# Values carried over the borders of four runs: applied by VectorE to each gathered group, or laid out by ScalarE ahead and joined

### Which function is being tuned?

```python
# layer 1
msg = relu(x[src] + edge_attr @ We + be)
aggr = segment_sum(msg, dst)
h = x + aggr
h = relu(h @ W1 + b1) @ W2 + b2          # then batch norm, relu
# layer 2, twice
msg = x[src] @ W_msg + edge_attr @ W_edge
agg = segment_max(msg, dst)
out = leaky_relu(agg + x @ W_root + b)
```

### What does the change do?

VectorE's 21 instructions a group go. ScalarE writes, for each of the three carried rows, a piece of 128x672 that holds it scaled by `span` (or shifted by `shut`) for each node, one group ahead, with 21 activations on 128x96. VectorE joins the three pieces into `cand` (two buffers) with two instructions on 128x672, and the gathered `agg` is joined with `cand` in one. In the first stage X is added to `cand` too, ahead of the gather's end.

```diff
-        def add_carried(e, agg, carried, it, v_carry):
+        def spread_carried(e, it, total, carried, piece, s_carried, v_cand, a_piece):
+            if it == 0:
+                e.wait_ge(s_carried, 16)
+            after(e, v_cand, 2 * it)
             for j in range(3):
-                after(e, v_carry, 3 * it + j)
                 for g in range(G):
                     q = it * G + g
-                    ins = e.scalar_tensor_tensor(agg[:, g, :], carried[:, j, :], span[:, j, q:q + 1], agg[:, g, :], ALU.mult, ALU.add)
-                ins.then_inc(v_carry, 1)
-            e.wait_ge(v_carry, 3 * it + 3)
+                    if total:
+                        ins = e.activation(piece[j][:, g, :], carried[:, j, :], ACT.Copy, scale=span[:, j, q:q + 1])
+                    else:
+                        ins = e.activation(piece[j][:, g, :], carried[:, j, :], ACT.Identity, bias=shut[:, j, q:q + 1])
+            ins.then_inc(a_piece, 1)
...
+        def join_carried(e, it, op, piece, cand, a_piece, v_cand):
+            e.wait_ge(a_piece, it + 1)
+            e.tensor_tensor(cand[it % 2][:, :, :], piece[0][:, :, :], piece[1][:, :, :], op).then_inc(v_cand, 1)
+            e.wait_ge(v_cand, 2 * it + 1)
+            e.tensor_tensor(cand[it % 2][:, :, :], cand[it % 2][:, :, :], piece[2][:, :, :], op).then_inc(v_cand, 1)
...
 # n3, vector
+                    def with_own(it):
+                        join_carried(e, it, ALU.add, piece, cand, a_piece, v_carry)
+                        e.wait_ge(v_carry, 2 * it + 2)
+                        e.tensor_tensor(cand[it % 2][:, :, :], cand[it % 2][:, :, :], X[:, tiles_of(it), :], ALU.add).then_inc(v_own, 1)
...
-                        add_carried(e, agg[it % 2], carried, it, v_carry)
+                        e.wait_ge(v_carry, 2 * it + 2)
                         after(e, t_tr, it - 1)
-                        e.tensor_tensor(h[it % 2][:, :, :], agg[it % 2][:, :, :], X[:, tiles_of(it), :], ALU.add).then_inc(v_h, 1)
+                        e.tensor_tensor(h[it % 2][:, :, :], agg[it % 2][:, :, :], cand[it % 2][:, :, :], ALU.add).then_inc(v_h, 1)
+                        if it + 1 < NG:
+                            with_own(it + 1)
...
 # n3, scalar (n4 alike, with False)
+                    spread_carried(e, 0, True, carried, piece, s_carried, v_carry, a_piece)
                     for it in range(NG):
+                        if it + 1 < NG:
+                            spread_carried(e, it + 1, True, carried, piece, s_carried, v_carry, a_piece)
                         e.wait_ge(t_tr, it + 1)
...
 # n4, vector
-                        raise_carried(e, agg[i], carried, it, v_carry)
+                        e.wait_ge(v_carry, 2 * it + 2)
                         after(e, v_conv, it - 1)
-                        e.tensor_tensor(both[i][:, :, :], agg[i][:, :, :], R[:, tiles_of(it), :], ALU.add).then_inc(v_sum, 1)
+                        e.tensor_tensor(cand[i][:, :, :], agg[i][:, :, :], cand[i][:, :, :], ALU.max).then_inc(v_top, 1)
+                        e.wait_ge(v_top, it + 1)
+                        e.tensor_tensor(both[i][:, :, :], cand[i][:, :, :], R[:, tiles_of(it), :], ALU.add).then_inc(v_sum, 1)
...
                         e.scalar_tensor_tensor(conv[i][:, :, :], both[i][:, :, :], 0.01, both[i][:, :, :], ALU.mult, ALU.max).then_inc(v_conv, 1)
+                        if it + 1 < NG:
+                            join_carried(e, it + 1, ALU.max, piece, cand, a_piece, v_carry)
...
 # n6, vector
-                        raise_carried(e, agg, carried, it, v_carry)
-                        V.give(e.tensor_tensor(both[:, :, :], agg[:, :, :], R[:, tiles_of(it), :], ALU.add), "sum")
+                        e.wait_ge(v_carry, 2 * it + 2)
+                        e.tensor_tensor(cand[it % 2][:, :, :], agg[:, :, :], cand[it % 2][:, :, :], ALU.max).then_inc(v_top, 1)
+                        e.wait_ge(v_top, it + 1)
+                        V.give(e.tensor_tensor(both[:, :, :], cand[it % 2][:, :, :], R[:, tiles_of(it), :], ALU.add), "sum")
                         V.wait(e, "sum", it)
                         V.give(e.scalar_tensor_tensor(conv[:, :, :], both[:, :, :], 0.01, both[:, :, :], ALU.mult, ALU.max), "leaky")
+                        if it + 1 < NG:
+                            join_carried(e, it + 1, ALU.max, piece, cand, a_piece, v_carry)
                         V.wait(e, "leaky", it)
...
 # n6, scalar
                     def body(it):
+                        if it + 1 < NG:
+                            spread_carried(e, it + 1, False, carried, piece, s_carried, v_carry, a_piece)
                         act_std(e, A, V, it, s2)
```

More of the change, by code:

```diff
@@ L1224, in build @@
             carried, s_carried, v_carry = ph.sb("carried", [P, 3, D]), ph.sem("carried"), ph.sem("v_carry")
+            v_own = ph.sem("own")
+            piece, cand, a_piece = [ph.sb(f"piece{j}", [P, G, D]) for j in range(3)], [ph.sb(f"cand{i}", [P, G, D]) for i in range(2)], ph.sem("a_piece")
             t_tr, t_m1, t_m2 = ph.sem("t_tr"), ph.sem("t_m1"), ph.sem("t_m2")
@@ L1244, in _ @@
                     for it in range(NG):
+                        if it == 0:
+                            with_own(0)
+                        e.wait_ge(v_own, it + 1)
                         e.wait_ge(s_g[it % 2], got_before[it % 2] + 16 * G * (it // 2 + 1))
-                        if it == 0:
-                            e.wait_ge(s_carried, 16)
-                        add_carried(e, agg[it % 2], carried, it, v_carry)
+                        e.wait_ge(v_carry, 2 * it + 2)
                         after(e, t_tr, it - 1)
-                        e.tensor_tensor(h[it % 2][:, :, :], agg[it % 2][:, :, :], X[:, tiles_of(it), :], ALU.add).then_inc(v_h, 1)
+                        e.tensor_tensor(h[it % 2][:, :, :], agg[it % 2][:, :, :], cand[it % 2][:, :, :], ALU.add).then_inc(v_h, 1)
+                        if it + 1 < NG:
+                            with_own(it + 1)
                         if it > 1:
@@ L1424, in build @@
             carried, s_carried, v_carry = ph.sb("carried", [P, 3, D]), ph.sem("carried"), ph.sem("v_carry")
+            v_top = ph.sem("own")
+            piece, cand, a_piece = [ph.sb(f"piece{j}", [P, G, D]) for j in range(3)], [ph.sb(f"cand{i}", [P, G, D]) for i in range(2)], ph.sem("a_piece")
             t_tr, t_mm, a_xT, a_tab = ph.sem("t_tr"), ph.sem("t_m1"), ph.sem("a_hT"), ph.sem("a_std")
@@ L1432, in _ @@
                 def _(e):
+                    join_carried(e, 0, ALU.max, piece, cand, a_piece, v_carry)
                     for it in range(NG):
@@ L1462, in _ @@
                 def _(e):
+                    spread_carried(e, 0, False, carried, piece, s_carried, v_carry, a_piece)
                     for it in range(NG):
                         i = it % 2
+                        if it + 1 < NG:
+                            spread_carried(e, it + 1, False, carried, piece, s_carried, v_carry, a_piece)
                         e.wait_ge(t_tr, it + 1)
```

### What does the profiler show before the change?

The page is one execution under the profiler, slowest core; times in us unless marked ns, Lnnn a source line. Parts: engine busy times, 40 slices in busy tenths (PEclk is TensorE's granted clock), DMA queues, the critical chain, the costliest instruction groups (busy, mean ns, idle before and its releaser), DMA issues. The chain is left out here.

```text
span 11473.1 us, 90637 instructions
## 1 busy us (share of the span) xinstructions
PE 4732.1 (41%) x15916; PEld 2930.6 (26%) x15916; DVE 7029.0 (61%) x14989; ACT 1471.3 (13%) x3447; POOL 8113.0 (71%) x8558
## 2 busy tenths in 40 slices
PE   3176666663333333343333333333333224455453
PEld 3066565662101010121111111111111123333332
DVE  9966666666555555545555555555555655555555
ACT  3011111111111111110000000000000013333333
POOL 2177777776777777747777776777777667777776
PEclk8555555555555555555555555555555555555555
DMA  3177788774333333223333333333333312222222
GB/s 95 60 201 204 204 204 206 206 203 121 98 100 98 99 99 99 81 71 99 99 99 98 99 99 82 99 98 100 98 99 99 82 53 82 81 82 82 81 82 69
DMA packets 1236139, 1265.56 MB, mean 110 GB/s; under 512 B 508534, under 2 KB 1093481, under 8 KB 1235209
## 3 DMA queue, kind: packets, MB, share of 16 engines
q0 software_dynamic: 303968, 521.40, 18.7%
q1 hardware_dynamic: 813169, 636.36, 17.6%
q10 hardware_dynamic: 118432, 101.99, 3.5%
HBM read 830.45 MB, written 428.30 MB: 110 GB/s over the span
## 5 line engine op out<-in xcount | busy, mean ns | idle before, releaser
L820 POOL DMA_INDIRECT e_got<-kv_tab,dst_cols x1664 | 1585.8, 953 | 514.8 <-issue 508.9
L1094 POOL DMA_INDIRECT e2a_got<-x_tab,src_cols x1616 | 1524.7, 944 | 596.1 <-issue 596.1
L1737 POOL DMA_INDIRECT e_got<-h_tab,e_idx x1616 | 1528.8, 946 | 535.9 <-issue 455.9
L1094 POOL DMA_INDIRECT e2b_got<-x_tab,src_cols x1616 | 1524.8, 944 | 512.5 <-issue 512.5
L1094 POOL DMA_INDIRECT e_got<-x_tab,src_cols x1616 | 1524.7, 944 | 507.2 <-issue 507.2
L1102 PE MATMUL e_EA<-we_We,e_attr 128*128 128x384 f32 x808 | 659.2, 920 | 1434.6 <-DMA e_attr<-in_attr_S 739.0
L1102 PE MATMUL e2a_EA<-we_W_edge,e2a_attr 128*128 128x384 f32 x808 | 658.6, 919 | 1336.6 <-DVE e2a_emsg L1114 701.6
L1102 PE MATMUL e2b_EA<-we_W_edge,e2b_attr 128*128 128x384 f32 x808 | 658.0, 918 | 1335.9 <-DVE e2b_emsg L1114 693.3
L830 PE MATMUL e_Q<-e_window,e_pick 128*128 128x96 f32 x3328 | 785.1, 413 | 725.8 <-issue 463.2
L830 PEld LDWEIGHTS e_Q<-e_window,e_pick 128*128 128x128 f32 x3328 | 702.4, 312 | 832.0 <-issue 626.8
L1114 DVE TENSOR_TENSOR e_emsg<-e_EA,e_got 128x384 f32<-128x384 f32 x404 | 225.4, 558 | 852.5 <-issue 840.8
(11 more groups left out here) (347 smaller groups left out, 10160.7 us busy)
## 6 DMA issues: line engine op xcount, KB each, us to landing
scan_out<-e_out SPq DMA_DIRECT2D x416, 200.0 KB
e_window<-q_tab SPq DMA_DIRECT2D x1664, 48.0 KB
scan_out<-e_out SPq DMA_DIRECT2D x404, 196.0 KB
scan_out<-e_out SPq DMA_DIRECT2D x404, 192.0 KB
scan_out<-e2a_out SPq DMA_DIRECT2D x404, 192.0 KB
scan_out<-e2b_out SPq DMA_DIRECT2D x404, 192.0 KB
e_rel<-rel_row ACTq DMA_DIRECT2D x416, 128.0 KB
e_keep<-keep_row ACTq DMA_DIRECT2D x416, 100.0 KB
```

Source lines behind the costliest of these rows:

```text
L820: e.indirect_dma_start(got[u][:, k, :], None, kv_tab, bass.IndirectOffsetOnAxis(dst_c[:, c * K + k:c * K + k + 1], axis=0)).then_inc(s_g[u ...
L1094: e.indirect_dma_start(got[c % RG][:, k, :], None, x_tab, bass.IndirectOffsetOnAxis(src_cols[:, c * K + k:c * K + k + 1], axis=0)).then_in ...
L1737: e.indirect_dma_start(got[u][:, k, :], None, h_tab, bass.IndirectOffsetOnAxis(idx[u][:, k:k + 1], axis=0)).then_inc(s_g[u], 16)
```

### How long did it take before?

| | |
|---|---|
| Median of 3 runs | 11476.99 us (11469.61 to 11478.08) |
| Profiled execution | 11475.01 us, span 11473.1 us |
| PE busy | 4732.1 us (41%) |
| DVE busy | 7029.0 us (61%) |
| ACT busy | 1471.3 us (13%) |
| POOL busy | 8113.0 us (71%) |

### What was expected?

POOL's gathers set the pace in the first two stages before the change; ScalarE's 5.7 us of pieces then lengthens rounds. Net of gains, 3 + 2 + 7 = 12 us slower; predicted 11489 us, 11462 to 11512 us in 8 of 10 cases.

### Faster or slower?

The kernel needs nearly the same time, 0.13% more.

| | before | after |
|---|---|---|
| Median of 40 runs | 11472.78 us | 11487.27 us |
| Lowest to highest | 11467.41 to 11482.51 us | 11480.42 to 11496.95 us |
| Ratio, 95% interval | | 1.0013 (1.0008 to 1.0018) |
| Span of the profiled execution | 11473.1 us | 11490.6 us |
| First, second, third node stage | 168.7, 87.0, 189.2 us | 175.3, 87.6, 198.4 us |

A forecast was written before the change was run, and what follows sets the result against it.

The forecast's parts named there:

- the feared case: ScalarE's activations not overlapping: 0.36 us each, 7.5 us a group, 33 us on top over 18 rounds, 11522 us.
- The second stage's was put at 10.7 us: Second-stage round on ScalarE: 5.7 us of pieces plus 5.0 us from first copy to end of second, against 9.2.
- the third's at 21.9 us: Third-stage loop: 14.5 us to ACT's last copy, 5.7 us of pieces, 1.7 us of joining, against 20.8 us shown.
- the stretch from the leaky step to ScalarE's last copy: Third stage, first part of the loop that closes through VectorE's joining ahead of the layer norm: 14.5 us.
- 3, 2 and 7 us: Net slowdowns forecast for the first, second and third node stages, summing to 12 us slower, 0.1%.
- the gross gain: All three stages, were ScalarE's part free: removing VectorE's 21 instructions a group would save about 5 + 4 + 12 = 21 us.
- the tail: End of the third stage, claimed to gain 4.3 us, as would each of its first two rounds.
- if the pieces hid everywhere, 11456 us: Case where ScalarE's pieces overlap so well that they hide in all stages: 11456 us, still within 0.2%.

### Why was the prediction right, and where it was not?

**The main cause of the measured outcome** is the 21 activations a group that ScalarE runs in order, 5.67 us, ahead of its other work. With ScalarE's pieces left out from the second group on, all else kept, the three stages took 439.3 us instead of 461.3: the pieces cost 22.0 us. With every piece written twice the stages took 118.7 us more, 21 groups times 5.6 us: nothing of the work was hidden. With the same work moved behind ScalarE's copy of the transposes, where it otherwise waits for TensorE, and done two groups ahead, 18.5 of the 22.0 us were gone: it is mostly where the work stands in ScalarE's order that costs, not that it is done. Whether the place or the greater lead gave more, no run tells.

**The balance.** Taking VectorE's block away gains 15.3 us when neither pieces nor joins are in the way (429.6 us against 444.9 before). VectorE's joins on 128x672 take back 9.7 us, ScalarE's pieces 22.0 us (taken away one after the other, the pieces first; the first group's pieces and two groups' joins stayed). That is 16.4 us more, the difference of the stages; the whole kernel showed 14.5 us. The medians of the whole time, each against the kernel before on its chip, agree: 14.5 us slower as changed, 8.3 us faster without the pieces, 19.0 us faster without the joins too.

**The direction held, and so did the mechanism that it rested on; that the sum came so near is in part luck.** The forecast was 12 us slower, by a longer round of ScalarE in each stage; the measured 14.5 us lie near it. Behind it stood a gain of 21 us and so a price of 33 us. Measured were a gain of 15.3 us and a price of 31.7 us, 22.0 for the pieces and 9.7 for the joins. So the gain was put too high and the joins' price on GpSimd at nothing, and ScalarE's price so high that it covered most of both.

**ScalarE's price held.** Seven scaled copies of 1.97 us in the last node stage gave an estimate of 5.7 us for 21; they took 5.66 to 5.68 us, with a shift instead of a scale as well. The Trainium skill, "ScalarE: Activation LUTs", section "What ACT_TABLE_LOAD costs", gives about 280 ns and 0.833 ns an element for an activation with one per-partition operand and an overlap of 93 ns: by it an estimate of 360 ns each and 267 ns from one to the next. The trace agrees: 362 ns each, 270 ns from one to the next. So the feared case of instructions that do not overlap did not come.

**The rounds held.** The second stage's was put at 10.7 us and was 10.5; the third's at 21.9 us and was 21.1 to 21.6 from the fourth group on. The working of the latter was loose: the stretch from the leaky step to ScalarE's last copy, counted as 14.5 us, is 14.7 us to the start of that copy and 15.4 us to its end, and the leaky step itself, 0.9 us, lies outside of the loop, since the next join follows it. And it describes the later rounds alone. From the stage's start to the first scatter it took 46.9 us before and 52.8 us after, 5.9 of the stage's 9.2 us: the first two rounds were shorter, 27.6 us together instead of 33.5, and the third took 32.5 us instead of 20.8, since GpSimd stood 13.9 us, before 1.5, until VectorE had the first scores.

**The stages were off in size.** The forecast had 3, 2 and 7 us; measured were 6.6, 0.6 and 9.2 us. In the first, ScalarE's round was 10.8 us, and the steps behind the last group's sum took longer too: from its end to the end of the statistics 9.1 us before and 10.9 us after. TensorE ran there at a lower clock. Windows over the first stage's end, of the kernel before (busy us and instructions by engine, granted clock, DMA share, GB/s):

```profile
core 0: us, PE busy (x) PEld busy (x) DVE busy (x) ACT busy (x) POOL busy (x), PEclk, DMA share, GB/s
4865.00:4878.00 13.00, 7.71 (x25) 3.82 (x24) 11.36 (x39) 4.11 (x5) 3.73 (x4) 0.85 0.07 19
4878.00:4889.00 11.00, 5.05 (x15) 1.84 (x13) 3.77 (x10) 4.68 (x6) 0.00 (x0) 0.86 0.00 0
```

and of the changed kernel:

```profile
4867.00:4886.00 19.00, 12.74 (x26) 4.94 (x25) 9.85 (x14) 13.65 (x38) 8.36 (x8) 0.59 0.08 21
4886.00:4898.00 12.00, 6.58 (x16) 2.57 (x14) 3.43 (x10) 4.22 (x5) 0.00 (x0) 0.78 0.00 0
```

A mean of 0.59 is mostly time at 1.2 GHz, 0.85 mostly at 2.4; the last group's seven transposes took 1.73 us against 0.97. But these 1.9 us are not shown to be the change's. With the change in the third stage alone, and so with the first as before, the same steps took 10.8 us, at a mean granted clock of 0.84 where the kernel before had 0.98. The execution of the kernel before had the faster clock there, and 5 to 6 us are left for the change, still twice the forecast.

**The step that was wrong** is the gross gain, "the sum would be about 5 + 4 + 12 = 21 us", if ScalarE's part were free. The first two terms were about right: 4.6 and 4.2 us with pieces and joins out of the way. The third was 6.5 us and not 12. The first two rounds gained 5.7 us together where 8.6 were counted, and the tail 3.4 where 4.3 were. The four rounds between, counted as unchanged, took 2.3 us longer: there GpSimd has 14 gathers and scatters to issue a round, and in that trace they follow each other with a single wait for VectorE, of 1.5 us. And the joins, entered only as 1.7 us on VectorE in the third stage, had a price on GpSimd that the prediction had no term for: a gather that begins while a wide join runs takes 1.2 to 1.6 us instead of 0.94. The trace of the kernel before had this to read, in gathers of 1.38 to 1.51 us beside its sums and leaky steps on 128x672. Leaving the joins out brought the rounds of the first stage from 9.6 to 8.7 us and the stages down by 9.7 us. So "if the pieces hid everywhere, 11456 us", 21 us under the kernel before, was wrong: with them gone the kernel came out 8.3 us under it, and only with the joins gone too or cut in sevenths 19.0 and 16.7 us. Why the missing price did not spoil the sum can be argued from the rounds: where the pieces set a round of 10.5 us, a gather round of 9.6 us costs nothing. No run took the joins away with the pieces in place.

### What carries over to other kernels?

Work given to an idle engine costs by its place in that engine's order, not by its share of the span: ScalarE was 13% busy, and still 5.7 us ahead of its turn stretched every round. Put such work where the engine waits for another, and early enough that nobody stops for it. When GpSimd's gathers set the pace, look at what VectorE runs beside them: two or three wide instructions in a row can take back what moving work off the path has won. Cutting them into short ones gave 10.5 us back here, with ScalarE's pieces out of the way, even though VectorE was busy longer. The two remedies together, all the work done, were not run.

### What did the runs show of the hardware?

- A DMA_INDIRECT on GpSimd takes 0.94 us beside a quiet VectorE, 0.94 to 1.09 us beside a row of 128x96 instructions with two tensor inputs in SBUF, and 1.2 to 1.6 us when it begins in the middle of one on 128x672 (0.86 us), be it TENSOR_TENSOR or SCALAR_TENSOR_TENSOR. It then ends later by what was left of the wide instruction, less 0.12 us: so in all 118 gathers of the first two stages that began with 0.37 to 0.81 us of one left. One that began ahead of the wide instruction or with it kept its 0.94 us in nearly all cases, as at 4858.46 us in the kernel before, where the sum started 0.06 us behind it. The same joins as seventh parts brought a round of seven gathers from 9.6 to 8.9 us.
- The Trainium skill, "SBUF — State Buffer", section "Who interferes with whom", says that `tensor_tensor` has no two-port mode but with both inputs in SBUF contends with GpSimd's reads, and the section "Summary: rules for kernel authors" that the second one to issue blocks until the first has finished. The trace agrees in this: only the gather that begins second is held, its delay of 0.25 to 0.69 us ends with the wide instruction, and it shrinks with the instruction's width. That it is the gather's read that is held up is the page's reading; no run here shows which access it is. The first section also tells of a probe in which `tensor_tensor` did not stall DMAs. The measurement decides: the indirect DMAs issued here were held up by it.
